# Layer 0's banded cross attention: the mask added after the scores, as 64x64 quadrant products, in place of two full products ahead of them

## The chip, the cores and the metric

The kernel runs on one core of a Trainium2 chip. The metric is the device time of one execution in microseconds (us), as a median over several. TensorE (PE) multiplies matrices into PSUM, its weight loads are kept apart as PEld, VectorE (DVE), ScalarE (ACT) and GpSimd (POOL) work beside it, and SyncE (SP) issues most DMAs. All engines run their own streams of instructions in order and wait for each other by semaphores.

## The reference, cut to what matters

The whole program is a two-layer decoder: an attention, a cross attention and a feed-forward part in each layer, with a layer norm behind every one. The change lies in the cross attention of layer 0, whose sequences have 128 positions and whose 16 heads have 16 dimensions:

```python
q, k, v = heads(x @ Wq.T + bq), heads(ctx @ Wk.T + bk), heads(ctx @ Wv.T + bv)
scores = einsum('bhqd,bhkd->bhqk', q, k) / sqrt(16)
idx = arange(S)                                        # S = 128
local = abs(idx[:, None] - idx[None, :]) <= WINDOW // 2     # WINDOW = 128
scores = where(local, scores, -inf)
attn = softmax(scores, axis=-1)
x = layernorm(x + (attn @ v) @ Wo.T + bo)
```

Since a key may be at most 64 positions away, only two corners of the 128x128 score matrix are masked: for query rows 0 to 63 some of the keys 64 to 127, and for query rows 64 to 127 some of the keys 0 to 63. The other two quarters are free of the mask.

## The kernel before, in words

`decoder_stages` runs the parts of the decoder one after another; each is a block in which every engine has its own stream, and at a block's end all engines meet. The block of the change is `l0_xattn` (L569 to L909). It works on 32 tiles (one batch element of 128 positions each) in groups of four. A tile has 16 heads, as two halves `u` of 8 heads. The score buffers `ps_s[0]` and `ps_s[1]` belong to the two halves; each has two PSUM banks `q`, and a bank holds four heads x 128 keys in fp32.

The order on every engine is written out by hand in `walk`, which goes through steps `s` and calls each function with its own lag. On TensorE a step is: `score(s)`, `transpose_e(s - 2)` (L779), one quarter of the projections of the next group (in turn `transposes` L724, `project_q` L733, `project_k` L740, `project_v` L748), `apply(s - 2)` (L788) and `multiply(s - 3)` (L800). On VectorE it is `shift(s)` (row maximum L874 and subtraction L877, once for each half), `sums(s - 1)` (L882, L885), in one step of four `bias_v` (L891), and `residual(s - 3)` (L900 and the layer-norm statistics). ScalarE takes the exponentials (L838) and copies out of PSUM (L844, L849), GpSimd multiplies the exponentials by the inverse sums (`scale_e`, L663).

In `score(n)`, for each half `u`, TensorE first waits until VectorE has read the half's buffer of the tile before (`shifted`). Then it writes the mask into both banks (L761), as a product of the 128x128 identity `identb` with `bandb`, the mask four times side by side, both bf16: 128 rows, 512 columns. The scores (L765) are added on top: four products of 32 rows and 256 columns in fp32, each of which the compiler turns into two records of the trace. The two products of one `c` take different 32-row strips of the array and write to different banks. The last product increments `scored`, for which VectorE's `shift` waits.

Of the kernel before, what the change touches and what calls it, by code (L numbers as in the profile page):

```python
# [15 lines left out]
P = 128  # L16
# [30 lines left out]
def item_done(eng, sem, n, inc=1):  # L47

    eng.wait_ge(sem, (n + 1) * inc)


def slot_free(eng, sem, n, depth, inc=1):

    if type(n) is int and n < depth:
        return
    eng.wait_ge(sem, (n + (1 - depth)) * inc)
# [512 lines left out]
def l0_xattn(nc, x_in, ctx, wq, wk, wv, wo, bq, bk, bv, bo, parity, x_out):  # L569
# [4 lines left out]
    with ExitStack() as stack:  # L574
        kit = Kit(nc, stack, "l0x")
        ident = kit.sb("ident", [P, P])
        identb = kit.sb("identb", [P, P], BF16)
        band = kit.sb("band", [P, 4, P])
        bandb = kit.sb("bandb", [P, 4, P], BF16)
# [9 lines left out]
        qt = kit.sb("qt", [P, 2, 2, GP])  # L589
        kt = kit.sb("kt", [P, 2, 2, 2, GP])  # L590
# [13 lines left out]
        ps_s = [kit.ps(f"ps_s{u}", [P, 2, 4, P]) for u in range(2)]  # L604
# [30 lines left out]
        with nc.Block() as block:  # L635
# [73 lines left out]
            def _(pe):  # L709
# [42 lines left out]
                def score(n):  # L752
                    g, t = n // G, n % G
                    if n == 0:
                        pe.wait_ge(band_ready, 1)
                        pe.wait_ge(made_b, 1)
                    item_done(pe, k_biased, g, 4)
                    for u in range(2):
                        slot_free(pe, shifted, 2 * n + u, 2)
                        for q in range(2):  # L760
                            pe.matmul(ps_s[u][:, q, :, :], identb[:, :], bandb[:, :, :], start=True, stop=False)  # L761
                        for c in range(2):
                            for q in range(2):
                                at = slice(32 * (2 * u + q), 32 * (2 * u + q) + 32)
                                last = pe.matmul(ps_s[u][:, q, 2 * c:2 * c + 2, :], qt[at, g % 2, c, t * P:(t + 1) * P],  # L765
                                                 kt[at, g % 2, c, :, t * P:(t + 1) * P], start=False, stop=c == 1)
                        last.then_inc(scored, 1)

                def transpose_e(n):
# [23 lines left out]
                def multiply(n):  # L793
# [5 lines left out]
                    for c in range(2):  # L799
                        last = pe.matmul(ps_e[1][:, 0:2, :].rearrange("p a b -> p (a b)"), ot[:, n % 2, c, :], w_o[:, c, :],  # L800
                                         start=c == 0, stop=c == 1)
                    last.then_inc(multiplied, 1)
                walk([(0, TILES, score), (2, TILES, transpose_e), at_part(0, transposes), at_part(1, project_q), at_part(2, project_k),
                      at_part(3, project_v), (2, TILES, apply), (3, TILES, multiply)])

# [1954 lines left out]
```

## Time and profile before

| what | us |
|---|---|
| median of three runs (2715.59 to 2717.06) | 2716.57 |
| the profiled execution, its own time | 2716.16 |
| its span, from the first to the last instruction | 2714.4 |
| TensorE busy in it | 2370.4 (87%) |
| VectorE busy in it | 1388.5 (51%) |
| TensorE's mean granted clock, as a share of full speed | 0.949 |

The profiled execution is one run of the program with the hardware profiler on. Its own time lies 0.4 us below the median of the others, and 1.8 us of it are outside the span. A record of TensorE lasts from its start to a modelled end; records overlap, so the distance between two starts, and not the length of one, says what a product costs in a row of them. Some matmul records are missing: of L761's 128 products 97 are there.

### The profile page before, as it was taken

The page shows a single profiled execution, that of the slowest core. Times are in us where ns is not written, and L with a number is a line of the kernel's source. Part 1 is how long each engine was busy: PE and PEld are TensorE (multiplying, and loading weights), DVE is VectorE, ACT ScalarE, POOL GpSimd, SP SyncE. Part 2 cuts the span into 40 slices and gives each one's busy share as a digit, 9 for nine tenths or more (in the row PEclk, how much of TensorE's full clock was granted, in tenths as well). Part 3 has the DMA queues.
Part 4 walks back from the last instruction along what each step waited for, and adds up shares of the span by engine and source line. Part 5 has one row for each costly group of instructions (what it writes and reads, how often), then busy time and mean ns, then how long its engine had stood idle before and what let it go on. Part 6 is the DMA issues. An engine that isn't in the chain of part 4 may idle for free. (4 is left out here: it accounts for less than half of the span.)

```text
span 2714.4 us, 44490 instructions
## 1 busy us (share of the span) xinstructions
PE 2370.4 (87%) x17103; PEld 1816.2 (67%) x17134; DVE 1388.5 (51%) x2497; ACT 1126.6 (42%) x1930; POOL 874.9 (32%) x850
## 2 busy tenths in 40 slices
PE   9688888699996668996989959999997799999994
PEld 4466666466664445754656648888886688888883
DVE  5598998477876850002354436877877111111113
ACT  2456666356564544432332315555564111111113
POOL 2455555144444680000010013544544122222221
PEclk9699999899999889997999979999998899999997
DMA  2143444510101649454111032233232766566634
GB/s 74 48 109 105 113 119 114 129 32 24 48 9 36 219 166 242 121 189 130 31 55 39 24 126 86 94 109 122 98 101 88 264 193 180 179 187 193 181 102 136
DMA packets 214465, 313.23 MB, mean 115 GB/s; under 512 B 63856, under 2 KB 196848, under 8 KB 201072
## 3 DMA queue, kind: packets, MB, share of 16 engines
q1 hardware_dynamic: 190992, 253.95, 30.7%
q0 software_dynamic: 14304, 18.69, 3.8%
q10 hardware_dynamic: 8960, 37.75, 3.6%
q8 instruction: 138, 2.26, 0.3%
q14 instruction: 71, 0.58, 0.1%
HBM read 187.58 MB, written 122.76 MB: 114 GB/s over the span
## 5 line engine op out<-in xcount | busy, mean ns | idle before, releaser
L2569 ACT ACTIVATE me_h<-me_ps_h 128x512 f32<-128x512 f32 x156 | 93.1, 597 | 454.1 <-PE me_ps_h L2549 454.1
L2607 DVE TENSOR_SCALAR me_yo<-me_ps_y,moe_xg 128x256 f32<-128x256 f32 x78 | 37.7, 484 | 476.3 <-PE me_ps_y L2558 410.0
L2497 POOL DMA_INDIRECT xo<-me_yo,me_row x78 | 121.8, 1562 | 441.5 <-DVE me_yo L2607 407.3
L2549 PE MATMUL me_ps_h<-me_xt,me_w 128*128 128x256 f32 x1024 | 226.3, 379 | 0.0
L2558 PE MATMUL me_ps_y<-me_w,me_h 128*128 128x256 f32 x1024 | 226.1, 379 | 0.0
L2558 PEld LDWEIGHTS me_ps_y<-me_w,me_h 128*128 128x128 f32 x1024 | 194.6, 190 | 26.5
L2549 PEld LDWEIGHTS me_ps_h<-me_xt,me_w 128*128 128x128 f32 x1024 | 192.1, 190 | 24.8
L327 POOL TENSOR_TENSOR l0ah_cm<-l0ah_c,l0ah_after 128x1024 f32<-128x1024 f32 x64 | 151.7, 2370 | 174.4 <-DVE l0ah_c L389 174.4
L2038 POOL TENSOR_TENSOR l1x_e<-l1x_e,l1x_ri 128x1024 f32<-128x1024 f32 x64 | 121.7, 1901 | 235.4 <-DVE l1x_ri L2322 235.4
L663 POOL TENSOR_TENSOR l0x_en<-l0x_e,l0x_ri 128x1024 f32<-128x1024 f32 x64 | 120.0, 1895 | 208.9 <-DVE l0x_ri L885 208.9
L984 PE MATMUL kv_ps<-kv_w_v,kv_ct 128*128 128x512 f32 x256 | 120.3, 610 | 21.6 <-PEq L82 12.4
L977 PE MATMUL kv_ps<-kv_ct,kv_w_k 128*128 128x256 f32 x512 | 121.8, 395 | 9.5 <-ACT kv_va L1023 6.2
L544 ACT ACTIVATE l0ah_f<-l0ah_ps_s 128x1024 f32<-128x1024 f32 x64 | 65.6, 1025 | 142.8 <-PE l0ah_ps_s L473 142.8
L2157 PE MATMUL l1x_ps_p<-l1x_xct,l1x_w_q 128*128 128x256 f32 x512 | 123.5, 385 | 0.0
L2195 PE MATMUL l1x_ps_o<-l1x_w_o,l1x_ot 128*128 128x256 f32 x512 | 120.4, 389 | 1.4 <-ACT l1x_ot L2268 1.4
L977 PEld LDWEIGHTS kv_ps<-kv_ct,kv_w_k 128*128 128x128 f32 x512 | 100.9, 199 | 30.5 <-ACT kv_va L1023 7.4
L2258 ACT ACTIVATE l1x_e<-l1x_sx 128x1024 f32<-128x1024 f32 x64 | 67.4, 1053 | 115.7 <-DVE l1x_sx L2313 115.6
L844 ACT ACTIVATE l0x_et<-l0x_ps_e 128x512 f32<-128x512 f32 x128 | 69.9, 595 | 99.0 <-PE l0x_ps_e L779 98.7
L1662 DVE TENSOR_SCALAR ma_zq<-ma_zp 128x1 f32<-128x1 f32 x1 | 0.2, 152 | 211.7 <-DMA ma_same<-in_msame 211.7
L2195 PEld LDWEIGHTS l1x_ps_o<-l1x_w_o,l1x_ot 128*128 128x128 f32 x512 | 95.9, 192 | 15.7 <-ACT l1x_ot L2268 1.7
L2319 DVE TENSOR_REDUCE l1x_rs<-l1x_e 128x8 f32<-128x1024 f32 x64 | 78.0, 1219 | 49.0 <-ACT l1x_e L2258 48.5
L2157 PEld LDWEIGHTS l1x_ps_p<-l1x_xct,l1x_w_q 128*128 128x128 f32 x512 | 93.5, 192 | 12.6 <-ACT l1x_xct L2243 0.3
(387 smaller groups left out, 5344.5 us busy)
## 6 DMA issues: line engine op xcount, KB each, us to landing
me_w<-in_w SPq DMA_DIRECT2D x32, 2048.0 KB, 9.5
xs<-dec_zero SPq DMA_DIRECT2D x31, 1032.0 KB, 7.0
k<-kv_kt ACTq DMA_DIRECT2D x16, 1024.0 KB, 6.0
v<-kv_va ACTq DMA_DIRECT2D x16, 1024.0 KB, 6.0
l1x_kt<-k SPq DMA_DIRECT2D x16, 1024.0 KB, 4.9
l1x_va<-v SPq DMA_DIRECT2D x16, 1024.0 KB, 5.6
moe_w_first<-in_w SPq DMA_DIRECT2D x7, 2048.0 KB, 10.3
moe_xg<-xs SPq DMA_DIRECT2D x39, 258.0 KB, 2.8
```

The lines of the kernel that those rows point to most:

```text
L327: pool.tensor_tensor(cm[:, n % 2, u, :, :], c[:, u, :, :], after[:, :].unsqueeze(1).to_broadcast([P, HALF, P]), ALU.add).then_inc(corr_mas ...
L663: pool.tensor_tensor(en[:, n % 2, u, :, :], e[:, n % 2, u, :, :], spread(ri[:, n % 2, u, :], P), ALU.mult).then_inc(e_scaled, 1)
L977: ins = pe.matmul(bank[:, c * self.GP:(c + 1) * self.GP], self.w_k[:, k, at], self.ct[:, g % 2, k, :], start=k == 0, stop=k == 1)
L984: ins = pe.matmul(bank[:, :], self.ct[:, g % 2, k, t * P:(t + 1) * P], self.w_v[:, k, 512 * c:512 * c + 512], start=k == 0, stop=k == 1)
L2038: pool.tensor_tensor(e[:, n % 2, u, :, :], e[:, n % 2, u, :, :], spread(ri[:, n % 2, u, :], P), ALU.mult).then_inc(e_scaled, 1)
L2157: last = pe.matmul(ps_p[i % 2][:, c * GP:(c + 1) * GP], w_q[:, k, at], xct[:, k, :], start=k == 0, stop=k == 1)
L2195: last = pe.matmul(ps_o[:, 0:2, :].rearrange("p a b -> p (a b)"), ot[:, c, :], w_o[:, c, :], start=c == 0, stop=c == C - 1)
L2319: dve.tensor_reduce(rs[:, n % 2, u, :], e[:, n % 2, u, :, :], AX.X, ALU.add).then_inc(summed, 1)
L2497: pool.indirect_dma_start(token_rows, bass.IndirectOffsetOnAxis(row[:, j % 2, q:q + 1], 0), yo[:, j % 2, q, :], None, compute_op=ALU.add). ...
L2549: last = pe.matmul(ps_h[i % HB][:, f % 2, :], weights(j)[:, FFN * c + f * P:FFN * c + f * P + P], xt[:, j % 2, c, :], start=c == 0, stop=c ...
L2558: last = pe.matmul(ps_y[q][:, 0:D], h[:, j % 2, f, q * P:(q + 1) * P], weights(j)[:, W2 + D * f:W2 + D * f + D], start=f == 0, stop=f == F ...
L2569: act.activation(h[:, j % 2, 2 * i:2 * i + 2, :], ps_h[i % HB][:, :, :], ACT.Gelu).then_inc(gelued, 1)
```

## The change

In `score`, the mask's two full products per half are taken away. The score products come first, and those of `c == 0` now start the accumulation in their bank. Behind them come four products per half, two for each bank: the upper 64 query rows with keys 64 to 127, and the lower 64 query rows with keys 0 to 63. Each takes a 64x64 block of the identity as weights and 4 x 64 = 256 columns of the mask, and writes 64 partitions of four runs of 64 columns. The last of them increments `scored`.

```diff
                     for u in range(2):
                         slot_free(pe, shifted, 2 * n + u, 2)
-                        for q in range(2):
-                            pe.matmul(ps_s[u][:, q, :, :], identb[:, :], bandb[:, :, :], start=True, stop=False)
                         for c in range(2):
                             for q in range(2):
                                 at = slice(32 * (2 * u + q), 32 * (2 * u + q) + 32)
-                                last = pe.matmul(ps_s[u][:, q, 2 * c:2 * c + 2, :], qt[at, g % 2, c, t * P:(t + 1) * P],
-                                                 kt[at, g % 2, c, :, t * P:(t + 1) * P], start=False, stop=c == 1)
+                                pe.matmul(ps_s[u][:, q, 2 * c:2 * c + 2, :], qt[at, g % 2, c, t * P:(t + 1) * P],
+                                          kt[at, g % 2, c, :, t * P:(t + 1) * P], start=c == 0, stop=False)
+                        for q in range(2):
+                            for lo in range(2):
+                                rows64, keys64 = slice(64 * lo, 64 * lo + 64), slice(64 - 64 * lo, 128 - 64 * lo)
+                                last = pe.matmul(ps_s[u][rows64, q, :, keys64], identb[rows64, rows64], bandb[rows64, :, keys64],
+                                                 start=False, stop=True)
                         last.then_inc(scored, 1)
```

## Rows read from the trace of the kernel before

**Rows 1.** The page's parts 1 and 2: engines, slices of 68 us.

```profile
PE 2370.4 (87%) x17103; PEld 1816.2 (67%) x17134; DVE 1388.5 (51%) x2497; ACT 1126.6 (42%) x1930; POOL 874.9 (32%) x850
...
PE   9688888699996668996989959999997799999994
```

**Rows 2.** Stretches of the stage: busy time (records) by engine, granted clock, DMA.

```profile
535.70:558.90 23.20, 20.62 (x163) 13.31 (x164) 18.39 (x19) 14.24 (x21) 11.54 (x6) 1.00 0.14 47
558.90:819.90 261.00, 247.69 (x1994) 161.43 (x2018) 206.35 (x240) 152.17 (x248) 111.79 (x75) 1.00 0.08 25
819.90:853.30 33.40, 28.56 (x283) 18.77 (x285) 31.24 (x35) 17.97 (x31) 17.12 (x13) 1.00 0.05 17
```

**Rows 3.** Who waited for whom, 558.9 to 819.9 us: total, times, longest.

```profile
POOL l0x_en L663 <- DVE l0x_ri L885: 155.7, 25, 7.6
ACT l0x_et L844 <- PE l0x_ps_e L779: 73.8, 48, 4.4
DVE l0x_r L900 <- PE l0x_ps_e L800: 40.8, 24, 2.3
...
DVE l0x_top L874 <- PE l0x_ps_s L765: 9.6, 24, 0.4
PE l0x_ps_e L779 <- ACT l0x_et L844: 9.6, 24, 0.4
```

**Rows 4.** TensorE in order of time: one step, starting with its scores.

```profile
678.67 0.38 PE L761 MATMUL l0x_ps_s<-l0x_bandb,l0x_identb 128*128 128x512 bf16 x1
678.98 1.13 PE L765 MATMUL l0x_ps_s<-l0x_kt,l0x_qt 32*128 32x256 f32 x8
680.04 0.61 PE L761 MATMUL l0x_ps_s<-l0x_bandb,l0x_identb 128*128 128x512 bf16 x2
680.58 1.13 PE L765 MATMUL l0x_ps_s<-l0x_kt,l0x_qt 32*128 32x256 f32 x8
681.64 1.09 PE L779 MATMUL l0x_ps_e<-l0x_ident,l0x_en 128*128 128x128 f32 x8
683.14 1.12 PE L779 MATMUL l0x_ps_e<-l0x_ident,l0x_en 128*128 128x128 f32 x8 [0.40 <-ACT l0x_et L844]
684.09 3.62 PE L748 MATMUL l0x_ps_p<-l0x_w_v,l0x_xct 128*128 128x256 f32 x16
```

**Rows 5.** Lines L761, L765, L748: ns min/median/max of a record.

```profile
L761 PE MATMUL l0x_ps_s<-l0x_bandb,l0x_identb x97: 379/379/390, 524.1 to 847.6; 128*128 128x512 bf16 x97
...
L765 PE MATMUL l0x_ps_s<-l0x_kt,l0x_qt x512: 374/374/478, 524.4 to 848.7; 32*128 32x256 f32 x171
...
L748 PE MATMUL l0x_ps_p<-l0x_w_v,l0x_xct x128: 379/379/483, 520.3 to 817.8; 128*128 128x256 f32 x128
```

**Rows 6.** TensorE in order of time, layer 0's attention: bf16, 256 columns.

```profile
303.95 0.61 PE L470 MATMUL l0ah_ps_s<-l0ah_guardb,l0ah_identb 128*128 128x256 bf16 x4
```

**Rows 7.** Lines L470 and L2188: ns min/median/max of a record.

```profile
L470 PE MATMUL l0ah_ps_s<-l0ah_guardb,l0ah_identb x256: 272/273/421, 87.5 to 464.2; 128*128 128x256 bf16 x128
...
L2188 PE MATMUL l1x_ps_o<-l1x_et,l1x_va x1024: 272/273/323, 1635.2 to 2079.3; 128*64 128x128 f32 x171
```

**Rows 8.** TensorE in order of time, layer 1's cross attention: halves of the array.

```profile
1760.60 1.16 PE L2168 MATMUL l1x_ps_s<-l1x_kt,l1x_qt 64*128 64x128 f32 x16
...
1764.44 1.09 PE L2188 MATMUL l1x_ps_o<-l1x_et,l1x_va 128*64 128x128 f32 x16
```

**Rows 9.** TensorE in order of time, the stage's third tile.

```profile
540.64 1.09 PE L779 MATMUL l0x_ps_e<-l0x_ident,l0x_en 128*128 128x128 f32 x8 [1.21 <-POOL l0x_en L663]
```

**Rows 10.** VectorE in order of time, the stage's last tiles.

```profile
829.47 0.43 DVE L904 BATCH_NORM_STATS2 l0x_stats<-l0x_r 128x6 f32<-128x256 f32 x1
829.93 0.18 DVE L907 BATCH_NORM_AGGREGATE l0x_mv<-l0x_stats 128x2 f32<-128x6 f32 x1
830.27 1.23 DVE L874 TENSOR_REDUCE l0x_top<-l0x_ps_s 128x8 f32<-128x1024 f32 x1
831.53 1.23 DVE L877 TENSOR_TENSOR l0x_sx<-l0x_ps_s,l0x_top 128x1024 f32<-128x1024 f32 x1
```

## The prediction

> **What bounds the kernel now.** I read the page first: TensorE is busy for 87% of the span, no other engine for more than 51% [rows 1]. That is an average, so I went to the stage of the change, which in the slices lies in the four 9s from the ninth to the twelfth and a little on either side. Cut into stretches, it shows 24 steady tiles in 261.0 us, 10.9 us each, with TensorE busy for 247.69 us, VectorE for 206.35, ScalarE for 152.17 and GpSimd for 111.79, and a granted clock of 1.00, the upper of TensorE's two levels [rows 2]. The waits say the same from the other side: every long wait of the stretch ends with TensorE or with VectorE behind it, and all that TensorE's products are seen to wait for there is 9.6 us, 24 times 0.40 us, for the copy of the first transposes [rows 3]. That wait starts with TensorE's own transposes and moves with them. So in these tiles TensorE's stream sets the pace, and the part of it to look at is `score`.
>
> In order of time [rows 4], the second half of `score` starts its scores at 680.58 us, the first at 678.98: one half costs 1.60 us. I take that apart. L748 has 16 records of 256 fp32 columns in 3.62 us, each 0.379 long [rows 4, 5], so the distance from start to start is (3.62 - 0.379)/15 = 0.216 us, and L761's 512 bf16 columns have the same 0.379 and so the same 0.216. The eight records of the scores run as four pairs side by side: 1.13 us for all, less 0.374 for the last one and 0.104 for the first one's delay, leaves 0.65 for three pairs, 0.216 again. So in 1.60 us there are 4 x 0.215 = 0.86 of scores and 2 x 0.215 = 0.43 of mask, and 0.31 is neither. The neither is two changes between forms of the array: from 128 rows to 32-row strips and back. Part of a change shows as a longer first record, whose weights must arrive: 0.478 against 0.374 for the scores, 0.390 against 0.379 for the mask [rows 5], 0.104 and 0.011. The rest, 0.31 - 0.115 = 0.195, is two drains of about 0.10 us. So changing into the scores costs 0.20 us and into the bf16 mask 0.11.
>
> **The change part by part.** *Removed:* per tile four products of 512 columns, 4 x 0.215 = 0.86 us, and one change of form, into the mask of the second half, 0.11; the mask of the first half follows `multiply`, which has the same form, and its weights load under the products ahead.
>
> *Added:* eight quadrant products, as two pairs per half. Their length: 256 bf16 columns are in the trace as L470, four products in 0.61 us, the last 0.273 long and the first about 0.01 late [rows 6, 7], so 0.109 each if they come one behind another. A pair's two members use different rows and different columns of the array. Whether they run side by side no row shows for such a diagonal, but its two sides are there [rows 8]: L2168 uses the upper and lower 64 rows in turn, L2188 the left and right 64 columns, and 16 records of 128 fp32 columns, which stream as long as 256 bf16 ones, take 1.16 and 1.09 us, eight times 0.109 and the last record, not sixteen times (1.9). So below a pair costs 0.11 (side by side, the second 0.01 later), above 0.22 (in turn). I take side by side: a half has two pairs, 2 x 0.109 + 0.007 = 0.225 us, above 0.436.
>
> *Changes of form:* a half now has one into the scores, 0.20 us, and one into the quadrants, which is not in the trace. The bounds: below, the 128-column bf16 load, 0.11; above, the 128-column fp32 load, 0.20. Between them lies the load of 64 columns, L2188, whose first record lasts 0.323 against 0.273 [rows 7]: 0.10 + 0.05 = 0.15. I take 0.15, since the length of the load is what grows from row to row. The change out of `score` into the transposes is there before and after. The Trainium skill ("TensorE: Matmul & The Clock Gate", section on weight-path modes) has the fast load only for weights of 128 columns that are not fp32. By that the 0.11 of the bf16 row would not carry over to a 64-column block, and the sum stays as it is with 0.15; by the 0.11 row the sum would be that of the lower end below.
>
> *Sum of a tile:* before, 0.43 + 0.20 + 0.86 = 1.49 us for the first half (its mask needs no change of form) and 1.60 for the second. After, each half has 0.20 + 0.86 + 0.15 + 0.225 = 1.435. The first half gains 0.055, since it now pays a change of form that it did not have; the second gains 0.165. Together 0.22 us a tile.
>
> *Moved:* `scored` is now incremented by the last quadrant product. The first half's increment, for which VectorE waits, comes 0.055 us earlier within `score`, not 0.22. `slot_free` on `shifted` now stands ahead of the scores instead of the mask; VectorE waits for TensorE there (L874, 24 times 0.40 us at most [rows 3]) and not the reverse, so the buffers are long free. No DMA and no other queue is moved.
>
> *Over the stage:* 32 tiles don't all pay. The first transposes wait 1.21 us for GpSimd, which follows from the second tile's scores [rows 9], so of tiles 0 to 2 only one full 0.22 and one 0.055 get through. Tiles 3 to 27 pass 0.22 each in full. Behind them come four tiles without projections: 33.40 us, with VectorE busy for 31.24 [rows 2]. There it stands still for 0.16 us before L874 (830.11 to 830.27), against 0.03 between two dependent instructions [rows 10], so it can give back at most 0.12 a tile, on two tiles; the others' first halves add 0.055 twice. Sum: 26 x 0.22 + 3 x 0.055 + 2 x 0.12 = 5.72 + 0.17 + 0.24 = 6.1 us. The end of the block is a meeting of all engines, and the rest follows it unchanged. 2716.16 - 6.1 = 2710.0 for a profiled execution; the median lies 0.4 higher, so 2710.4 us, 0.23% less.
>
> With the change into the quadrants at 0.11, a half costs 1.395, a tile gains 0.30, the first half 0.095: 7.8 + 0.29 + 0.24 = 8.3 us, 2708.2. With 0.20, a half costs 1.485, a tile gains 0.12 and the first half next to nothing: 3.1 + 0.02 + 0.24 = 3.4 us, 2713.2.
>
> **The rivals.** *The quadrants don't run side by side.* The place is the second member of each pair, which writes to the same PSUM bank as the first. The side-by-side rows don't exclude it: the row halves of L2168 and the strips of L765 write to different banks, and the column halves of L2188 share a bank but use all rows. If the second member starts 0.109 after the first, a half costs 0.20 + 0.86 + 0.15 + 0.436 = 1.646, the first half loses 0.156, a tile 0.156 + 0.046 = 0.20. Then TensorE sets the pace in the last tiles too: 28 x 0.20 + 3 x 0.156 = 6.1 us more, 2722.7. It decides from a delay of about 0.06 us on, where 0.22 a tile is used up by four such delays. The Trainium skill ("TensorEngine Tiling (Array Packing)", section on PSUM pressure) says that different row tiles can't access one PSUM bank at the same time. Taken as a wait, that is this rival and its 2722.7. For side by side speaks that the two members write different partitions, as the column halves do; so I give it 0.13.
>
> *The change into the quadrants is dear.* Everything as forecast, but the load of the quadrants isn't covered any better than that of the scores, 0.20 us: 2713.2, no measurable difference. Rows for 128 columns speak for it, the 64-column row against it. 0.20.
>
> *The gain is caught by another engine.* VectorE or GpSimd would have to be next: then the pace stays and only the start and end pay, under 0.5 us, 2716. In the last tiles that is what I count on. In the others VectorE has 206.35/24 = 8.6 us of work in 10.9, so it would take ten times this gain. 0.07.
>
> **How the numbers follow.** Forecast 0.60, dear change 0.20, one behind another 0.13, caught 0.07. A measurement of this kernel can tell about 0.2%, 5.4 us, from no change. The forecast's 6.1 us is just beyond it; it stays beyond as long as the change into the quadrants costs less than 0.163 us (26 (0.52 - 2s) + 3 (0.205 - s) + 0.24 = 5.43). So faster 0.60; the dear change and the caught gain make 0.27 for the same; slower 0.13. The range reaches from 2707.8 (the cheap end of the change of form, and the spread of the runs) to 2716.5 (the caught gain); the case in which the pairs go one behind another is left out. The forecast's own range is 2707.8 to 2711.2.
>
> **What would show it.** In the changed trace the distance between the scores of the two halves should be 1.43 us in place of 1.60. The quadrant records should be about 0.273 us long, the first of a half about 0.05 longer, and come as pairs with starts 0.01 apart and the next pair 0.11 later; 0.11 between all four is the first rival, a first record 0.1 longer the second. The 24 steady tiles should take 261.0 - 24 x 0.22 = 255.7 us, with VectorE's waits for the scores no longer than now. If the tiles stay at 10.9 us while `score` is shorter, the third rival holds. The prediction is wrong if writing four runs of 64 columns slows a product, if a change of form between strips and quadrants drains longer than the 0.10 us found here, or if the shorter stage shifts later ones against their transfers.

## The result and the profile after

The changed kernel took 2705.27 us (median of six, 2703.95 to 2712.07), against 2716.82 us for the kernel before (six, 2713.51 to 2719.24): ratio 0.9962, 95% interval 0.9949 to 0.9975. It is faster, as forecast, but by 11.5 us where 6.1 were expected, and 2.5 us below the low end of the range. Measured a second time, the difference of the medians was 6.9 us. The sections below ask what of this belongs to the change.

In the 24 steady tiles, from the fifth tile's scores to the 29th's, the profile shows the gain where it was looked for. The columns are those of [rows 2]; the second stretch is the three steps after them.

```profile
560.50:814.30 253.80, 241.76 (x2113) 160.63 (x2112) 206.47 (x240) 152.48 (x248) 111.83 (x75) 1.00 0.08 26
814.30:839.50 25.20, 21.25 (x229) 14.49 (x228) 24.08 (x26) 13.94 (x24) 13.34 (x11) 1.00 0.07 22
```

That is 253.8 us where it was 261.0 [rows 2], 0.297 us a tile, with the other engines' work unchanged. TensorE in order of time, one step, to be laid beside [rows 4]:

```profile
676.55 1.13 PE L763 MATMUL l0x_ps_s<-l0x_kt,l0x_qt 32*128 32x256 f32 x8
677.62 0.41 PE L768 MATMUL l0x_ps_s<-l0x_bandb,l0x_identb 64*64 64x256 bf16 x4
677.95 1.13 PE L763 MATMUL l0x_ps_s<-l0x_kt,l0x_qt 32*128 32x256 f32 x8
679.01 0.41 PE L768 MATMUL l0x_ps_s<-l0x_bandb,l0x_identb 64*64 64x256 bf16 x4
679.35 1.09 PE L782 MATMUL l0x_ps_e<-l0x_ident,l0x_en 128*128 128x128 f32 x8
680.85 1.12 PE L782 MATMUL l0x_ps_e<-l0x_ident,l0x_en 128*128 128x128 f32 x8 [0.40 <-ACT l0x_et L847]
```

The halves' scores start 677.95 - 676.55 = 1.40 us apart, before 1.60. Four quadrant products take 0.41 us from the first start to the last end, so they do run in pairs: in turn, their last start alone would come 0.33 us behind the first, and a record lasts 0.27. The quadrants' and the scores' records, ns min/median/max:

```profile
L768 PE MATMUL l0x_ps_s<-l0x_bandb,l0x_identb x256: 269/281/294, 525.4 to 842.1; 64*64 64x256 bf16 x128
...
L763 PE MATMUL l0x_ps_s<-l0x_kt,l0x_qt x512: 374/374/478, 524.3 to 841.7; 32*128 32x256 f32 x171
```

Two of four quadrant records are first ones of their block, so the median lies between; what counts is 294 against 269, a weight load that delays the first pair by 0.024 us (0.293 against 0.269 in most halves), half of what L2188 shows [rows 7].

Outside the steady tiles the stage gives something back. At the third tile (TensorE in order of time) the wait of [rows 9] has grown from 1.21 to 1.70 us, as TensorE is done with the scores sooner by more than GpSimd is with its product:

```profile
538.50 0.41 PE L768 MATMUL l0x_ps_s<-l0x_bandb,l0x_identb 64*64 64x256 bf16 x4
540.61 1.09 PE L782 MATMUL l0x_ps_e<-l0x_ident,l0x_en 128*128 128x128 f32 x8 [1.70 <-POOL l0x_en L663]
542.46 1.89 PE L782 MATMUL l0x_ps_e<-l0x_ident,l0x_en 128*128 128x128 f32 x8 [0.76 <-POOL l0x_en L663]
544.14 4.53 PE L740 MATMUL l0x_ps_p<-l0x_xct,l0x_w_k 128*128 128x512 f32 x8
```

The second row of transposes lasts 1.89 us in place of 1.09, because TensorE is granted its lower level (1.2 GHz) there for a while. The same happens at the end. Below are two stretches from the last tile's scores to the end of the stage, of this profile and of the changed kernel's second one; the latter has the third tile in its first row:

```profile
839.50:871.90 32.40, 20.81 (x185) 14.96 (x184) 14.96 (x25) 14.80 (x28) 14.41 (x14) 0.82 0.10 33
```

```profile
540.90:546.90 6.00, 5.97 (x22) 4.18 (x23) 5.04 (x5) 2.97 (x5) 4.96 (x3) 0.72 0.08 11
838.80:871.00 32.20, 19.78 (x185) 13.95 (x184) 14.99 (x25) 14.84 (x28) 14.39 (x14) 0.85 0.10 34
```

Both show a lower mean clock, 0.72 around the third tile and 0.82 and 0.85 at the end. Two more profiles of the kernel before tell whether that is the change's own.

### The profile page after: what moved, and what is told of

Read it like the earlier page. It is cut to its first block and busy times, and to the rows that moved or that the text cites. A ratio compares the mean times of both kernels' runs of the same rounds, so it can differ in the third digit from the quotient of the medians.

```text
span 2710.3 us, 44777 instructions
## 1 busy us (share of the span) xinstructions
PE 2364.3 (87%) x17262; PEld 1817.2 (67%) x17262; DVE 1389.2 (51%) x2497; ACT 1127.4 (42%) x1930; POOL 875.9 (32%) x850
```

## The experiments

**The two kernels again.** The changed kernel unchanged, timed and profiled, and later the kernel before, profiled twice.

> The changed kernel once more. Theory: the change is worth its shorter score part alone, 0.29 us a tile (10.58 in place of 10.87 over four steps), 8 to 8.5 us in all; what the median shows beyond that (11.5 us) is time at the lower granted clock that differs from execution to execution, in stages that the change does not touch. So the 24 steady tiles take 253.8 us as in the first profile (261.0 before), the ratio lies between 0.9955 and 0.9975, and stages behind the cross attention that have the same granted clock as before have the same length within 0.5 us. Rival: the change also shortens another stage by about 3 us (its transfers meet it at another time); then the feed-forward or a later stage is shorter by 2 us or more at the same clock.

Measured: 2706.36 us (seven, 2701.22 to 2710.12) against 2713.23 (24, 2710.16 to 2722.59), ratio 0.9967, 0.9956 to 0.9978. The steady tiles took 253.8 us again. The theory's 8 to 8.5 us for the whole stage were too many, as the stage itself shows. Here it is from the last copy of keys ahead of the first scores (L831, in the changed kernel L834) to its end, in the second profiles of before and of the changed kernel:

```profile
522.20:876.60 354.40, 324.24 (x2650) 210.25 (x2648) 274.84 (x320) 200.38 (x326) 151.09 (x104) 0.99 0.08 26
```

```profile
522.60:871.00 348.40, 317.49 (x2778) 211.56 (x2776) 274.71 (x320) 200.38 (x326) 151.12 (x104) 0.98 0.09 27
```

Before takes 354.4 us in each of three profiles. The changed kernel takes 348.4 us here and 349.7 in its first profile, where the lower clock lasted longer.

> The kernel before, unchanged, for a second profile. Theory: the changed kernel gives back about 1.4 us behind the last scores, since TensorE's granted clock falls there for 7 us in each of its profiles and for 3.4 us in the first profile of the kernel before; then this part is 30.7 us long here again, with 3.4 us or less at the lower clock. Rival: this is chance of the single execution; then the part is 32 us long here, with 7 us at the lower clock. In both cases the 24 steady tiles take 261.0 us.

> The kernel before, unchanged, for a third profile, with the same question as the second: 30.7 us behind the last scores and 3.4 us or less at the lower clock if the changed kernel's loss there is its own, 32 us and 7 us if it is chance.

Measured: 2712.77 and 2708.05 us in one execution each. Around the third tile and behind the last scores, the kernel before in its second and third profile:

```profile
540.30:546.30 6.00, 4.60 (x23) 2.94 (x24) 5.64 (x5) 2.83 (x5) 4.96 (x4) 1.00 0.10 7
845.90:876.60 30.70, 18.91 (x182) 12.93 (x180) 15.07 (x25) 15.20 (x29) 14.39 (x14) 0.92 0.10 35
```

```profile
538.60:544.60 6.00, 4.57 (x22) 2.93 (x23) 5.67 (x5) 2.80 (x5) 4.96 (x4) 1.00 0.04 8
844.20:875.00 30.80, 18.96 (x182) 12.96 (x180) 15.10 (x25) 15.23 (x29) 14.39 (x14) 0.91 0.10 36
```

The clock stays at 1.00 at the third tile and at 0.91 to 0.92 at the end in each of three profiles of before, and is lower in both of the changed kernel. So neither loss is the chance of one execution. From the third tile's transposes to its `apply` (L788, now L791) before needs 6.3 us and the changed kernel 8.0 and 7.0 in its two profiles: 1.7 and 0.7 us lost. The rows of before at the end begin with the load of the mask's weights; counted from the last tile's first product, 30.5 us became 32.4 and 32.1, so 1.9 and 1.6 us are lost. For the whole stage the change is worth 354.4 - 348.4 = 6.0 us, and 4.7 us in the first profile.

That the lower clock makes the loss at the end can be seen from the transposes of the last tile but one on. Here is this stretch in the kernel with the order alone changed (below), in before, and in the second and first profile of the changed kernel:

```profile
857.63:876.24 18.61, 9.73 (x108) 7.12 (x108) 4.41 (x11) 9.24 (x18) 8.69 (x11) 0.93 0.10 35
```

```profile
856.92:876.28 19.36, 11.44 (x108) 8.37 (x108) 4.41 (x11) 9.57 (x18) 8.69 (x11) 0.86 0.10 36
```

```profile
849.78:870.97 21.19, 12.63 (x108) 9.11 (x108) 4.42 (x11) 9.46 (x18) 8.69 (x11) 0.78 0.09 31
```

```profile
850.47:871.94 21.47, 13.68 (x108) 10.11 (x108) 4.41 (x11) 9.45 (x18) 8.70 (x11) 0.74 0.09 31
```

The work is the same in all four, and the time grows as the mean clock falls, from 18.6 us at 0.93 to 21.5 us at 0.74. TensorE has waited for GpSimd just ahead of each, 2.67, 2.52, 2.61 and 2.62 us long, so the length of this wait doesn't tell where the clock falls.

What the timed differences show beyond these 6.0 us is, as far as the profiles tell, scatter of executions. The attention of layer 1, which the change doesn't touch, has several lengths in the profiles of one and the same kernel: 364.7, 360.2 and 358.0 us in the three of before. Here are the first and the third:

```profile
1222.60:1587.30 364.70, 306.10 (x1282) 209.27 (x1282) 156.04 (x290) 113.22 (x168) 27.56 (x28) 0.94 0.18 53
```

```profile
1221.40:1579.40 358.00, 300.10 (x1282) 206.98 (x1282) 156.03 (x290) 113.27 (x168) 27.58 (x28) 0.95 0.18 54
```

At the clock of 0.94 the changed kernel has 364.3 us there, in line with the first. No other stage is shorter in it at the same clock, so the rival of a second gain finds no support. That the executions timed differ by 6.9 or 11.5 us and not by 6.0 is not settled run by run, since only the profiled ones can be taken apart: 6.0 us is a ratio of 0.9978, at the edge of the second interval and outside the first. The two medians of the changed kernel lie 1.1 us apart, but the 2716.82 of before, from six executions, is 3.6 us above the 2713.23 from 24. Most of what the first comparison shows beyond the second is therefore its high start.

**Order alone.** Scores first, the two full products behind them.

```diff
-for q in range(2):
-    for lo in range(2):
-        ...
+for q in range(2):
+    last = pe.matmul(ps_s[u][:, q, :, :], identb[:, :], bandb[:, :, :], start=False, stop=True)
```

> Order alone: scores first, then the two full 128x512 mask products per half, no quadrants. Theory: only TensorE's own time counts. Each half then pays both changes of form, 0.20 into the scores and 0.11 into the mask, so the halves' scores start 1.60 us apart as before and the first half loses 0.11: the 24 steady tiles take 261.0 + 24 x 0.11 = 263.6 us, the whole about 3 us more, ratio about 1.001. Rival: putting the mask behind the scores helps by itself (scores can start without the mask, VectorE is fed at another time); then the 24 tiles take 261.0 us or less and the ratio is at or below 1.000.

Measured: 0.9999 (0.9990 to 1.0008). The steady tiles took 259.9 us, 1.0 less than before and not 2.6 more. The halves are 1.60 us apart, as expected; the sum had left out that the mask behind the scores has the form of the transposes that follow, which the trace shows in order of time:

```profile
679.78 1.13 PE L763 MATMUL l0x_ps_s<-l0x_kt,l0x_qt 32*128 32x256 f32 x8
680.85 0.60 PE L766 MATMUL l0x_ps_s<-l0x_bandb,l0x_identb 128*128 128x512 bf16 x2
681.38 1.13 PE L763 MATMUL l0x_ps_s<-l0x_kt,l0x_qt 32*128 32x256 f32 x8
682.45 0.60 PE L766 MATMUL l0x_ps_s<-l0x_bandb,l0x_identb 128*128 128x512 bf16 x2
682.89 1.04 PE L779 MATMUL l0x_ps_e<-l0x_ident,l0x_en 128*128 128x128 f32 x8
```

The transposes start 0.44 us after the two products' first, their bare streaming, so a change of form of 0.15 us is saved there (0.10, and 0.055 by which the transposes' first record is longer when they follow the strips); 2 x 1.60 against 1.49 + 1.60 + 0.15 is 0.04 a tile less, 1.0 in 24. The order gives nearly nothing; the quadrants make the gain: in the same order, 259.9 - 253.8 = 6.1 us of the steady tiles are theirs.

This kernel also says something on the clock. Its third tile:

```profile
541.00:547.00 6.00, 5.24 (x20) 3.57 (x21) 4.91 (x5) 2.28 (x4) 4.96 (x3) 0.72 0.14 19
```

The clock falls there as in the changed kernel, though TensorE has all the old work to do and waits 1.29 us for GpSimd, little more than the 1.21 of before. So the smaller products are not needed for that loss. At the end, in the first of the four stretches above, it loses less than before does.

**Column halves.** All 128 rows of the identity's 64 columns, same outputs.

```diff
-last = pe.matmul(ps_s[u][rows64, q, :, keys64], identb[rows64, rows64], bandb[rows64, :, keys64],
+last = pe.matmul(ps_s[u][rows64, q, :, keys64], identb[:, rows64], bandb[:, :, keys64],
```

> Column halves in place of quadrants: the same four products per half with the same outputs, but with all 128 rows of the identity's 64 columns and of the mask (128x64 form, as layer 1's products have it, in bf16). Theory: the change into the quadrants is cheap (first record 0.024 us longer, not 0.05) because bf16 weights load faster than fp32 ones, whatever the rows; then this form costs the same: halves 1.40 us apart, 24 steady tiles 253.8 us, ratio 0.996 to 0.997. Rival: it is cheap because only 64 rows are loaded per block; then the first record is 0.05 longer here, halves are 1.43 us apart, and the 24 tiles take 255.2 us.

Measured: 0.9970 (0.9958 to 0.9982), halves 1.40 us apart, steady tiles 254.0 us. Its records:

```profile
L768 PE MATMUL l0x_ps_s<-l0x_bandb,l0x_identb x256: 272/285/297, 524.2 to 840.1; 128*64 128x256 bf16 x128
```

297 - 272 = 25 ns: the number of rows has nothing to do with it.

**Quadrants in fp32.** Same shape, other type.

```diff
-... identb[rows64, rows64], bandb[rows64, :, keys64],
+... ident[rows64, rows64], band[rows64, :, keys64],
```

> The quadrants with the identity and the mask in fp32 instead of bf16, shape and order as in the changed kernel. Theory: a weight load of 64 columns costs 0.05 us at a change of form in fp32 and 0.024 in bf16, whatever the rows. The first quadrant record is then 0.05 us longer than the later ones, and since each product becomes two records of 0.215 us in place of one of 0.107, the halves' scores start 1.40 + 0.645 + 0.026 = 2.07 us apart; 24 steady tiles take 253.8 + 24 x 1.34 = 286 us. Rival: the load is cheap because the blocks are small; then the first record is 0.024 us longer also here (2.04 us).

Measured: 2743.69 us in one execution, steady tiles 286.2 us. The records:

```profile
L768 PE MATMUL l0x_ps_s<-l0x_band,l0x_ident x512: 375/377/428, 525.1 to 880.8; 64*64 64x256 f32 x171
```

428 - 377 = 51 ns. So a change into 64 columns costs 0.05 us of weight load in fp32 and 0.024 in bf16, at any number of rows.

**Another order of the quadrants.** The two banks of one block next to each other.

```diff
-for q in range(2):
-    for lo in range(2):
+for lo in range(2):
+    for q in range(2):
```

> The same quadrant products in another order: both banks of the upper quadrant, then both banks of the lower one, so that neighbours use the same block of the array. Theory: the two quadrants of a bank run side by side only when they are neighbours; here the second, and the fourth, wait for their block, so a half takes three times 0.105 instead of two, the halves' scores start 1.50 us apart instead of 1.40, and the 24 steady tiles take 253.8 + 24 x 0.21 = 258.8 us, ratio about 0.999. Rival: starts are set by something else than the block (order does not matter); then 1.40 us and 253.8 us remain.

Measured: 0.9971 (0.9961 to 0.9981), halves 1.40 us apart, steady tiles 254.0 us: the theory fell. In order of time the four still fill 0.41 us:

```profile
685.90 0.41 PE L768 MATMUL l0x_ps_s<-l0x_bandb,l0x_identb 64*64 64x256 bf16 x4
686.24 1.13 PE L763 MATMUL l0x_ps_s<-l0x_kt,l0x_qt 32*128 32x256 f32 x8
```

The third product of the stream, for the free block, must have started beside the first, ahead of the second. The records don't name blocks, so this is inferred from the times. The starts of the single records fit it: the second of two that run side by side starts 0.003 to 0.004 us behind the first in the changed kernel, and 0.006 to 0.007 here, in all 64 halves, as if the one written between them cost its place in the stream and no more. The kernels of strips try this on a larger scale.

**Four strips.** Both halves' scores in turn, then both halves' quadrants.

```diff
-for u in range(2):
-    slot_free(pe, shifted, 2 * n + u, 2)
-    for c in range(2):
+for u in range(2):
+    slot_free(pe, shifted, 2 * n + u, 2)
+for c in range(2):
+    for u in range(2):
         for q in range(2):
             ...
+for u in range(2):
     for q in range(2):
         for lo in range(2):
             ...
     last.then_inc(scored, 1)
```

> Both halves' scores first, the products of the two halves in turn, so that all four 32-row strips of the array are in use, and then both halves' quadrants: three changes of form a tile in place of five, and four slots of scores in place of eight. Theory: changes of form and slots are what the scores cost; a tile's score part then takes 0.20 + 4 x 0.215 + 0.12 + 4 x 0.107 = 1.61 us in place of 2.80, TensorE's steps would shrink from 10.6 to 9.4 us, but the first half's scores come later within it, and the chain scores, shift, sums, GpSimd's product (11.2 us) to the second pair of transposes one step on allows about 9.6 us a step. So 24 steady tiles take 228 to 234 us, the four last ones get slower (about 9.6 in place of 8.4), and the whole is 2686 to 2695 us, ratio 0.990 to 0.993. Rival: strips of different halves do not run together; then a tile's score part is 2.4 us and the gain over the changed kernel is under 9 us (ratio 0.993 to 0.995).

Measured: 2692.45 us, 0.9927 (0.9913 to 0.9941), the fastest of those timed several times. Steady tiles 233.3 us, at the slow end of what was expected. In order of time, and the wait that then sets the step:

```profile
688.14 1.15 PE L764 MATMUL l0x_ps_s<-l0x_kt,l0x_qt 32*128 32x256 f32 x16
689.22 0.62 PE L770 MATMUL l0x_ps_s<-l0x_bandb,l0x_identb 64*64 64x256 bf16 x8
690.53 1.09 PE L784 MATMUL l0x_ps_e<-l0x_ident,l0x_en 128*128 128x128 f32 x8 [0.69 <-POOL l0x_en L663]
```

```profile
PEld l0x_ps_e L784 <- POOL l0x_en L663: 19.0, 24, 1.0
```

Sixteen records in the time that eight took. TensorE is now held up by GpSimd in each step, 19.0 us in 24.

**Strips half by half.** The same, with all products of the first half ahead of the second's.

```diff
-for c in range(2):
-    for u in range(2):
+for u in range(2):
+    for c in range(2):
```

> As the kernel of four strips, but all products of the first half stand ahead of all of the second half in TensorE's stream. Theory, from the run in which the order of the quadrants made no difference: a product whose block of the array is free starts ahead of earlier ones that wait for theirs; then the sixteen records of the scores still run four at once, 1.13 us in all, starts 0.215 apart, and the 24 steady tiles take as long as with the halves in turn. Rival: products start strictly in the order of the stream; then the second half's scores overlap only the last slot of the first's, the sixteen records take about 1.8 us, and a step is 0.65 us longer.

Measured: 2692.22 us in one execution, steady tiles 233.5 us.

```profile
686.80 1.16 PE L764 MATMUL l0x_ps_s<-l0x_kt,l0x_qt 32*128 32x256 f32 x16
687.89 0.62 PE L770 MATMUL l0x_ps_s<-l0x_bandb,l0x_identb 64*64 64x256 bf16 x8
```

Still four at once, though the first half's eight records stand ahead: in strict order the row would be about 1.8 us long (seven starts 0.216 apart and the last record). In most tiles the first records of the four strips start 0, 0.007, 0.013 and 0.020 us after the first with the halves in turn, and 0, 0.006 to 0.007, 0.026 to 0.027 and 0.033 to 0.034 here. With two records to a product, that is 0.0033 us for each record written ahead, in both orders. So the stream did have the order that the kernel wrote, and the third strip's product started past two products that waited for their strips.

**Full products in the last four tiles.** Quadrants only before them.

```diff
+if n >= TILES - 4:
+    for q in range(2):
+        pe.matmul(ps_s[u][:, q, :, :], identb[:, :], bandb[:, :, :], start=True, stop=False)
...
-for q in range(2):
+if n < TILES - 4:
     ...
```

> Quadrants for the first 28 tiles, the two full products ahead of the scores, as in the kernel before, for the last four. Theory: in the last four tiles VectorE sets the pace, so the shorter score part brings nothing there, and with less to do TensorE falls to its lower clock earlier (at 850 us for 7 us, against 857 us for 3.4 us before), which costs 1.4 us from the last scores to the stage's end. With the full products in these tiles that part is 30.7 us again in place of 32.1, and the stage is about 1 us shorter than the changed kernel's for the same start: 253.8 us for the 24 steady tiles, 25.6 for the three steps behind them, 30.7 for the rest. Rival: the lower clock at the end has nothing to do with the last tiles' work; then the rest stays at 32.1 us and the stage is longer by the 0.3 to 0.5 us that the last steps lose.

Measured: 0.9980 (0.9971 to 0.9989). The last steps took 25.7 us as before, but from the last scores on:

```profile
839.50:871.80 32.30, 20.07 (x181) 13.82 (x180) 15.06 (x25) 15.08 (x29) 14.39 (x14) 0.85 0.10 33
```

The theory fell: with the old work in the last tiles the mean clock is as low as in the changed kernel's second profile. So the loss doesn't come by way of the last tiles' products, and what fixes when the lower level begins there stays open.

**Projections ahead of the transposes,** in the kernel of four strips; on ScalarE the copies that belong to them are put in the same order.

```diff
-walk([(0, TILES, score), (2, TILES, transpose_e), at_part(0, transposes), ... at_part(3, project_v), (2, TILES, apply), ...
+walk([(0, TILES, score), at_part(0, transposes), ... at_part(3, project_v), (2, TILES, transpose_e), (2, TILES, apply), ...
...
-walk([(2, TILES, copy_et), at_part(0, copy_xct), ... at_part(2, bias_k), (0, TILES, exponentials),
+walk([at_part(0, copy_xct), ... at_part(2, bias_k), (2, TILES, copy_et), (0, TILES, exponentials),
```

> The kernel of four strips, with the projections' quarter ahead of the transposes of the exponentials on TensorE, and its copies ahead of theirs on ScalarE. Theory: in the kernel of four strips TensorE waits in each step for GpSimd's product (18.3 us over 23 steps) because the transposes stand right behind the shorter scores; with 2.3 to 3.5 us of projections between, the product is ready, and TensorE's own 9.4 us set the step. 24 steady tiles take 226 to 229 us in place of 234.4, the whole about 2685 us, ratio 0.989 to 0.991. Rival: VectorE, with 8.6 us of work a step and 9.8 in the step with the projected values, is already the next bound; then the 24 tiles stay at 233 to 235 us and the ratio at 0.9927.

Measured: 0.9977 (0.9968 to 0.9986), steady tiles 253.8 us: worse than both theories. The waits over 235 us of these tiles, with total, times and longest; the two rows are one wait, seen by the weight load and by the product:

```profile
PEld l0x_ps_e L793 <- ACT l0x_et L849: 20.4, 22, 0.9
PE l0x_ps_e L793 <- ACT l0x_et L849: 15.1, 22, 0.7
```

The wait for GpSimd is gone, but the projections had also stood between the transposes and `apply`, and covered ScalarE's copy; now `apply` waits for it, and ScalarE for the projections' results before it can copy at all.

## Why the prediction was wrong, point by point

*TensorE sets the pace in the steady tiles, and all of a tile's gain comes through:* right. 24 x 0.297 = 7.1 us came off the 261.0, and VectorE, GpSimd and ScalarE kept their work [rows 2]. The third rival is out there.

*The quadrants of a bank run side by side:* right. The records of a pair start 0.003 to 0.004 us apart and the four last 0.41 us. The Trainium skill's rule on PSUM pressure ("TensorEngine Tiling (Array Packing)"), taken as a wait, would have given the first rival; no wait between row halves in one bank shows here.

*One change of form into the quadrants, "I take 0.15":* this term was mis-sized. It is 0.10 + 0.024 = 0.12 us. The value came from the only row with 64 columns, L2188, but that row is fp32, and the runs with column halves and with fp32 quadrants show that the type makes the 0.05 and the shape does not. The Trainium skill's rule on fast weight loads ("TensorE: Matmul & The Clock Gate", section on weight-path modes) was read as support for 0.15. The trace agrees with it in so far as the 64-column load at 0.024 is dearer than the 128-column one at 0.011 [rows 5], but the step from there to an fp32 row's price was mine. So a half costs 1.40, as measured, and not 1.435, a tile gains 0.09 + 0.20 = 0.29, and the steady tiles 1.8 us more than the 5.3 forecast. The lower bound of 0.11 was the nearer one.

*Over the stage, outside the steady tiles:* the work behind the last scores, which the sum took as unchanged, grew by 1.6 us, and the first four tiles gave 0.0 where 0.22 + 0.055 + 0.22 = 0.5 was expected, both with the lower clock in stretches where TensorE waits. The last steps gave 0.5 (25.7 to 25.2 us) where 0.35 was expected. In sum, 0.0 + 7.1 + 0.5 - 1.6 = 6.0 us. That this is nearly the forecast's 6.1 is luck: the cheaper change of form and the lower clock, neither of them foreseen, cancel.

*The median and the range:* here the forecast failed. The sum started from a median of three executions, 2716.57 us, that lay within 1.5 us of each other, and the low end was the cheap change of form less 0.4 us for the spread of the runs. That spread was mis-sized. In later measurements the median of the kernel before was 2713.23 (24 executions), 2713.98 and 2712.87, with single ones from 2708.1 to 2722.6; the profiles show stages elsewhere with several lengths. The start was some 3.3 us too high, and 2713.23 - 6.1 = 2707.1 already lies below the low end. A change of 6 us read from six executions of each kernel came out as 11.5. What made the first six of before slow was not traced and stays open.

## What to carry to other kernels

Price a weight load by a row of the same data type as well as the same number of columns, and put work of one form together: the kernel of four strips came out 21.5 us ahead of before, with the smaller mask products in it. Against the changed kernel its sum saves four slots of scores a tile, 0.86 us, and two changes of form, about 0.3 us, so most of this comes from four strips at work at once. When a saving moves TensorE's waits, look at the granted clock behind them: here it took back 1.6 of 7.6 us. And before a range is set by a few runs, look in the trace for stages whose length varies from one profile to the next.

## What the runs showed of the hardware that was not expected

Products for different blocks of the array were not held to the order of the stream. With the quadrants' order turned, and with the eight score records of one half ahead of those of the other, the records still fill two and four blocks at once: 0.41 us for four quadrants, 1.16 us for sixteen score records, as with the products in turn (1.15). The place in the stream shows only in the starts, by about 0.0033 us a record. The Trainium skill ("TensorE: Matmul & The Clock Gate", part 3 on packing small matmuls) has matmuls start and end strictly in the order of the program; these times don't fit that, and the measurement decides.

The load that delays the first product after a change of form was 0.104 us for the scores' 128 columns in fp32, 0.050 for 64 in fp32, 0.024 for 64 in bf16 and 0.011 for 128 in bf16. The transposes (L782), also 128 columns in fp32, pay 0.055, so the kind of product counts too. The other part of a change between strips and mask products, what is left of the distance between two halves, came out at about 0.10 us for the full products, the column halves and the quadrants in both types.
